# A recommendation tower on eight cores: a bias row spread by TensorE, field copies loaded row by row in one transfer, and the z2 products in column quarters

**Trace summary.** How to read it: one execution, slowest core, us unless ns; L and a number is a source line. 1 busy time by engine, 2 the same in 40 slices (tenths; PEclk the granted TensorE clock), 3 DMA queues, 4 the chain that set the end, 5 groups by cost and what they waited for, 6 DMA issues and landing times. The chain is left out here.

```text
span 110.5 us, 1730 instructions; the slowest of 8 cores (107.5 to 110.5 us)
## 1 busy us (share of the span) xinstructions
PE 97.5 (88%) x510; PEld 77.6 (70%) x510; DVE 72.6 (66%) x213; ACT 58.6 (53%) x191; POOL 78.8 (71%) x75
## 2 busy tenths in 40 slices
PE   4990896976679879996999999999999999989992
PEld 2430995754468657884888878888878887689990
DVE  4005775895297946877996698994599599850021
ACT  3102272943958704718845787655687778520121
POOL 2778888985068988888998798998989949820000
PEclk9999589999999999999999999999999999999999
DMA  2795969572582582100389999100150000000000
GB/s 31 134 263 143 305 119 276 118 177 37 70 225 51 67 217 44 8 6 25 28 186 231 309 406 369 74 3 0 30 174 0 6 3 0 0 0 6 0 0 0
DMA packets 7143, 11.44 MB, mean 104 GB/s; under 512 B 2729, under 2 KB 4368, under 8 KB 7134
## 3 DMA queue, kind: packets, MB, share of 16 engines
q1 hardware_dynamic: 6156, 10.99, 38.1%
q0 software_dynamic: 704, 0.17, 2.1%
q10 hardware_dynamic: 274, 0.17, 0.6%
HBM read 11.11 MB, written 0.22 MB: 102 GB/s over the span
## 5 line engine op out<-in xcount | busy, mean ns | idle before, releaser
L644 ACT ACTIVATE prod<-t_bank,x0t 128x128 f32<-128x128 f32 x152 | 43.3, 372 | 20.0 <-PE t_bank L489 19.3
L763 DVE SCALAR_TENSOR_TENSOR prod<-t_bank,x0t,prod 128x128 f32<-128x128 f32 x148 | 41.3, 342 | 12.2 <-ACT prod L644 7.4
L397 POOL TENSOR_TENSOR prod<-prod 128x512 f32<-128x512 f32 x27 | 37.5, 1390 | 5.2 <-DVE prod L771 1.5
L485 PE MATMUL t_bank<-w_hi,x_hi 128*128 128x512 f32 (+1 forms) x80 | 35.6, 446 | 4.7 <-issue 2.2
L489 PE MATMUL t_bank<-w_hi,x_lo 128*128 128x512 f32 (+1 forms) x80 | 31.1, 389 | 0.0
L486 PE MATMUL t_bank<-w_lo,x_hi 128*128 128x512 f32 (+1 forms) x80 | 30.9, 386 | 0.0
L412 POOL DMA_INDIRECT emb<-in_table,idx x22 | 24.8, 1128 | 5.9 <-issue 5.6
L485 PEld LDWEIGHTS t_bank<-w_hi,x_hi 128*128 128x128 f32 x80 | 15.1, 188 | 9.3 <-issue 2.8
L489 PEld LDWEIGHTS t_bank<-w_hi,x_lo 128*128 128x128 f32 x80 | 15.0, 188 | 3.5 <-issue 0.2
L461 PE MATMUL x_bank<-pair_sb,w_pair 117*128 117x144 f32 (+2 forms) x70 | 15.6, 341 | 1.5 <-DVE pair_sb L716 1.5
L486 PEld LDWEIGHTS t_bank<-w_lo,x_hi 128*128 128x128 f32 x80 | 15.1, 188 | 2.4
(11 more groups left out here) (93 smaller groups left out, 80.2 us busy)
## 6 DMA issues: line engine op xcount, KB each, us to landing
w_raw<-in_w SPq DMA_DIRECT2D x9, 256.0 KB
w_raw<-in_w SPq DMA_DIRECT2D x3, 640.0 KB, 10.7
pair_sb<-fields SPq DMA_DIRECT2D x6, 255.9 KB
pair_sb<-fields SPq DMA_DIRECT2D x3, 307.1 KB
pair_sb<-in_top SPq DMA_DIRECT2D x1, 768.0 KB, 10.6
w_raw<-in_w SPq DMA_DIRECT2D x1, 576.0 KB, 12.3
pair_sb<-in_top SPq DMA_DIRECT2D x1, 512.0 KB, 4.0
pair_sb<-fields SPq DMA_DIRECT2D x3, 153.6 KB
```

The costliest lines, as they stand in the source:

```text
L397: pool.tensor_tensor(a, a, b, ALU.add).then_inc(summed[t], 1)
L485: pe.matmul(acc, hi, w1_hi[:, cols], start=True, stop=False)
L644: scaled = act.activation(slot, t_bank[c % T_BANKS][:, u * H:(u + 1) * H], ACT.Copy, scale=x0t[:, t, j:j + 1])
L763: last = dve.scalar_tensor_tensor(unit, t_bank[c % T_BANKS][:, u * H:(u + 1) * H], x0t[:, t, j:j + 1], added, ALU.mult, ALU.add)
```

**Timings so far.**

| what | value |
|---|---|
| time, three executions | 112.72, 119.18, 119.18 us |
| profiled execution, time | 112.38 us |
| profiled execution, span of its slowest core (core 1) | 110.5 us |
| spans of the eight cores | 107.5 to 110.5 us |
| TensorE matmul busy | 97.5 us (88%) |
| VectorE busy | 72.6 us (66%) |
| ScalarE busy | 58.6 us (53%) |
| GpSimd busy | 78.8 us (71%) |

**Task.**

```python
def _cin_layer(X0, Xi, W, b):            # X0 (512, 39, 16), W (128, 39 * Fi)
    Wr = W.reshape(H, 39, Fi)
    return jnp.einsum('hjk,bjd,bkd->bhd', Wr, X0, Xi) + b[None, :, None]
X0 = e                                   # e: tbl_f[ids[:, f]] for 39 fields
Xi = X0
for W, b in Ws:                          # three layers of 128
    Xi = _cin_layer(X0, Xi, W, b)
    res.append(Xi.sum(axis=2))
z = jnp.concatenate(res, axis=1)         # (512, 384)
h = jnp.concatenate([z, dense_ctx], axis=1)
h = jnp.maximum(h @ W_top1 + b_top1, 0.0)   # 400 -> 512
h = jnp.maximum(h @ W_top2 + b_top2, 0.0)   # 512 -> 256
y = h @ W_top3                               # 256 -> 1
```

**Modification.**

- The bias b1 is loaded as one row, early; TensorE multiplies it by a column of ones into a bank, and ScalarE copies the result to `b1_sb`. It was a load broadcast to 128 partitions.
- The 117 rows of the first layer are ordered (field, copy) in place of (copy, field). So each of `first` and `pair_sb` is filled by one load of 117 rows in place of three loads of 39. The pair weights are loaded in this order, and VectorE rearranges the selection matrices.
- z2 is made for two groups of 32 samples, each on four column quarters of TensorE (32 partitions of a bank each). The first 24 products of group 0 stand ahead of the last G, the other 15 and all of group 1 behind it. Each group is copied and folded by itself.
- The last x2 is summed completely by VectorE (one more addition) and goes through one pass of products, in place of two passes that accumulate.
- The first top layer's products with z0 and the dense inputs are eight narrow ones (128 outputs by 64 samples), three outputs' worth ahead of the last G and one behind; they were four wide ones of 256 columns, a copy by ScalarE and four fold products.

Semaphore declarations and a few sizes are left out.

```diff
 SHORT_SUM = LAST - 1
-LAST_STEPS, EARLY_STEPS = 3, 4
+LAST_STEPS, EARLY_STEPS = 4, 4
 SUM_STEPS = [GROUPS + 1] * SHORT_SUM + [GROUPS] + [LAST_STEPS]
...
 FEATURES = 3
-Z2_PARTS = 2
+Z2_QUARTERS = 4
+Z2_GROUPS = 2
+Z2_SAMPLES = BC // Z2_GROUPS
+Z2_FIRST = 24
+LATE_FEATURES = 1
 WARM_UP = 6
...
 G_COPY_AT = G_AT
-FOLDS_BEFORE_G, FOLDS_AFTER_G = (0, 1), (2, 3)
...
         select_sb = sb("select_sb", [ROWS, SELECT_COLS])
+        first_select = sb("first_select", [ROWS, ROWS])
+        second_select = sb("second_select", [ROWS, COPIES * SECOND_FIELDS])
+        x0_rows = sb("x0_rows", [ROWS, F])
         thirds = sb("thirds", [ROWS, THIRDS, GATHERS[SELECTED] * D])
...
         b1_sb = sb("b1_sb", [P, H])
+        b1_row = sb("b1_row", [1, H])
+        ones_row = sb("ones_row", [1, P])
         w_pair_b = prod[0:ROWS, 1, 0:BLOCKS, :].rearrange("p b h -> p (b h)")
...
         dense = sb("dense", [P, BC])
-        fold_half = sb("fold_half", [P, Z2_PARTS, BC])
         z0 = sb("z0", [P, BC])
-        z2_parts = sb("z2_parts", [P, H])
+        z2_parts = sb("z2_parts", [P, Z2_GROUPS, H])
+        fold_quarter = sb("fold_quarter", [P, Z2_SAMPLES])
         z2 = sb("z2", [P, BC])
-        h1_parts = sb("h1_parts", [P, TOP1 // Z2_PARTS])
         h1 = sb("h1", [P, M1, BC])
...
         x0t_bank, x1_bank, g_bank = pb("x0t_bank"), pb("x1_bank"), pb("g_bank")
-        h1_parts_bank = x1_bank
-        h1_bank = [x1_bank, g_bank, t_bank[0], t_bank[1]]
-        z2_parts_bank, z2_bank, y_bank = x0t_bank, t_bank[2], x0t_bank
-        h2_bank = [t_bank[3], t_bank[4]]
+        h1_bank = [x1_bank, t_bank[3], t_bank[0], t_bank[1]]
+        z2_parts_bank, z2_bank, y_bank = [g_bank, x0t_bank], t_bank[2], x0t_bank
+        h2_bank = [g_bank, t_bank[4]]
...
             sp.dma_start(ids_sb[:, :], ids).then_inc(ids_loaded, 16)
-            sp.dma_start(w_pair[:, :], pair_a).then_inc(pair_w_loaded, 16)
-            sp.dma_start(w_pair_b, pair_b).then_inc(pair_w_loaded, 16)
+            sp.dma_start(b1_row[:, :], b1).then_inc(b1_loaded, 16)
+            sp.dma_start(w_pair[:, :], pair_a.rearrange("(i f) n -> f i n", i=COPIES)).then_inc(pair_w_loaded, 16)
+            sp.dma_start(w_pair_b, pair_b.rearrange("(i f) n -> f i n", i=COPIES)).then_inc(pair_w_loaded, 16)
             load_w1(0)
...
             load_w1(1, 2)
-            sp.dma_start(b1_sb[:, :], b1.to_broadcast([P, H])).then_inc(b1_loaded, 16)
...
                 dram, pitch = fields_dram[k].tensor, PITCH[k]
-                for i in range(COPIES):
-                    sp.dma_start(first[i * F:(i + 1) * F, part_cols(k)],
-                                 bass.AP(dram, i * BLOCKS * pitch, [[pitch, F], [1, WIDTH[k]]])).then_inc(first_loaded[k], 16)
+                sp.dma_start(first[:, part_cols(k)],
+                             bass.AP(dram, 0, [[pitch, F], [BLOCKS * pitch, COPIES], [1, WIDTH[k]]])).then_inc(first_loaded[k], 16)
...
                     sp.wait_ge(l0_mm, k - PAIR_RING + 1)
-                for i in range(COPIES):
-                    sp.dma_start(pair_sb[k % PAIR_RING][i * F:(i + 1) * F, 0:BLOCKS * pitch],
-                                 bass.AP(dram, REACH * pitch, [[pitch, F], [1, BLOCKS * pitch]])
-                                 ).then_inc(second_loaded[k], 16)
+                sp.dma_start(pair_sb[k % PAIR_RING][0:ROWS, 0:BLOCKS * pitch],
+                             bass.AP(dram, REACH * pitch, [[pitch, F], [0, COPIES], [1, BLOCKS * pitch]])
+                             ).then_inc(second_loaded[k], 16)
...
-            def select(bank, begin):
-                return pe.matmul(bank[0:ROWS, 0:WIDTH[SELECTED]], select_sb[:, begin:begin + ROWS],
+            def select(bank, rows):
+                return pe.matmul(bank[0:ROWS, 0:WIDTH[SELECTED]], rows,
                                  thirds[:, :, :].rearrange("p t x -> p (t x)"), start=True, stop=True)
...
                     pe.wait_ge(pair_ready[k], next(n + 1 for n, (_, end) in enumerate(PAIR_GROUPS) if b < end))
-                if b == 0 and k > 0:
-                    pe.wait_ge(z0_ready, k)
+                if b == 0:
+                    pe.wait_ge(*((z0_ready, k) if k > 0 else (b1_ready, 1)))
                 mm = pe.matmul(x1_bank[:, 0:WIDTH[k]], w_pair[:, b * H:(b + 1) * H], pairs[k][:, b, :],
...
                 else:
-                    pe.wait_ge(first_loaded[k], 16 * COPIES)
+                    pe.wait_ge(first_loaded[k], 16)
                 if t > 0:
...
                     pe.wait_ge(diag_ready, t)
-                pe.matmul(x0t_bank[:, 0:F], first[:, tile_cols(t)], ident[0:ROWS, :], start=True, stop=True).then_inc(x0t_mm, 1)
+                pe.matmul(x0t_bank[:, 0:F], first[:, tile_cols(t)], x0_rows[:, :], start=True, stop=True).then_inc(x0t_mm, 1)
...
             def g_product(step):
-                t = g_steps[step][0]
+                t, bank, begin, end = g_steps[step]
                 pe.wait_ge(summed[t], SUM_STEPS[t])
...
                     pe.wait_ge(g_act_copied, step)
-                g_pass(step, x2[:, t % X2_RING, :]).then_inc(g_mm, 1)
-            def g_pass(step, x2_part, start=True, stop=True):
-                t, bank, begin, end = g_steps[step]
-                return pe.matmul(bank[:, 0:(end - begin) * TB], x2_part,
-                                 diag[:, t % DIAG_RING, begin:end, :].rearrange("p j b -> p (j b)"), start=start, stop=stop)
+                pe.matmul(bank[:, 0:(end - begin) * TB], x2[:, t % X2_RING, :],
+                          diag[:, t % DIAG_RING, begin:end, :].rearrange("p j b -> p (j b)"), start=True, stop=True).then_inc(g_mm, 1)
...
             warm_up(WARM_UP)
-            pe.wait_ge(select_loaded, 16)
+            pe.wait_ge(ones_row_set, 1)
+            pe.wait_ge(b1_loaded, 16)
+            pe.matmul(x1_bank[:, 0:H], ones_row[:, :], b1_row[:, :], start=True, stop=True).then_inc(b1_mm, 1)
+            pe.wait_ge(selects_ready, 2)
             pe.wait_ge(thirds_ready, 1)
-            select(first_bank, 0).then_inc(first_selected, 1)
+            select(first_bank, first_select[:, :]).then_inc(first_selected, 1)
             for b in range(BLOCKS - 1):
-                select(second_bank[b], ROWS + b).then_inc(second_selected, 1)
+                select(second_bank[b], second_select[:, COPIES * b:COPIES * b + ROWS]).then_inc(second_selected, 1)
             pe.wait_ge(w_pair_ready, 1)
...
-            select(second_bank[BLOCKS - 1], ROWS + BLOCKS - 1).then_inc(second_selected, 1)
+            select(second_bank[BLOCKS - 1], second_select[:, COPIES * (BLOCKS - 1):]).then_inc(second_selected, 1)
             for b in range(1, BLOCKS):
                 layer0(SELECTED, b)
-            pe.wait_ge(small_loaded, 16)
+            pe.wait_ge(x0_rows_ready, 1)
             transpose_x0(0)
...
-            def first_layer_wide():
-                pe.wait_ge(tail_loaded, 16 * TAIL_LOADS)
-                pe.wait_ge(wt_loaded, 16 * WT_LOADS)
-                pe.wait_ge(z0_ready, PARTS + 1)
-                width = TOP1 // Z2_PARTS
-                halves = [(h1_parts_bank[h * BC:(h + 1) * BC, 0:width], slice(h * width, (h + 1) * width)) for h in range(Z2_PARTS)]
-                for out_half, cols in halves:
-                    pe.matmul(out_half, z0[:, :], wt1[:, 0, cols], start=True, stop=False)
-                for out_half, cols in halves:
-                    pe.matmul(out_half, dense[:, :], wt1_dense[:, cols], start=False, stop=True).then_inc(h1_parts_mm, 1)
-            def fold_first_layer(m):
-                if h1_bank[m] is g_bank:
-                    pe.wait_ge(g_act_copied, LAST - 1)
-                if h1_bank[m] in t_bank:
+            def first_layer_begun(m):
+                if h1_bank[m] is t_bank[3]:
+                    pe.wait_ge(g_act_copied, LAST + 1)
+                elif h1_bank[m] in t_bank:
                     pe.wait_ge(*scaled_before(TILES, t_bank.index(h1_bank[m])))
-                half, part = divmod(m, M1 // Z2_PARTS)
-                pe.matmul(h1_bank[m][:, 0:BC], h1_parts[:, part * P:(part + 1) * P], fold_half[:, half, :], start=True, stop=False)
+                first_layer(m, 0, z0[:, :], start=True)
+                pe.matmul(h1_bank[m][:, 0:BC], wt1_dense[:, m * P:(m + 1) * P], dense[:, :], start=False, stop=False)
+            def z2_products(group, begin, end):
+                if begin == 0:
+                    pe.wait_ge(g_act_copied, (LAST - 1, LAST + 2)[group])
+                for j in range(begin, end):
+                    for load, (first_of_load, _) in enumerate(W2_LOADS):
+                        if group == 0 and j == first_of_load:
+                            pe.wait_ge(w2_loaded[load], 16)
+                    part = j % Z2_QUARTERS
+                    samples = slice(group * Z2_SAMPLES, (group + 1) * Z2_SAMPLES)
+                    mm = pe.matmul(z2_parts_bank[group][part * Z2_SAMPLES:(part + 1) * Z2_SAMPLES, 0:H], G[:, j, samples],
```

(102 more changed lines are left out.)

**Predicted.** It took the front, where TensorE waits for data, and the serial chain behind the last T chunk as bounds. From the profiled 112.4 us, front -0.8 and tail +0.3 gave 111.9 us, within 109.0 to 118.0.

**After the run.** New time over old: 1.023, so slower.

| | before | change |
|---|---|---|
| median of 14 executions | 115.41 us (112.32 to 119.59) | 118.81 us (115.02 to 120.30) |
| ratio, disturbed executions left out | | 1.023, 95% interval 1.0145 to 1.0317 |
| profiled execution, time | 112.38 us | 115.02 us |
| profiled execution, slowest span | 110.5 us (core 1) | 113.2 us (core 3) |

Executions in which the cores of one die ran over 1% longer at a lower granted clock, or which took over 1.5% more than the fastest of their kernel, count as disturbed; the medians include them, the ratio does not. The interval lies above 1 and reaches to both sides of 1.02: slower, and whether by 2% isn't settled. It rests on two or three executions of the change.

The account below looks back on a forecast made before the run.

Parts of the forecast that it names:

- The front wins 0.8 us by the shorter issues.: Front, where TensorE waits for data: dropped fold copies and single loads of `first` and `pair_sb` take 0.8 us off.
- the bias row only as a possible delay: Front: the bias row ahead of the pair weights may delay them by about one issue.
- One issue takes 0.43 us.: Front: one issue each for `first` and `pair_sb`, estimated 0.43 us, replaces three loads taking 1.25 and 1.34 us.
- The idle of 0.88 us for the pair copies is mostly won back.: Front: VectorE idled 0.88 us for the loads' landing before the product TensorE awaits; single issues win back most.
- The tail loses 0.3 us at 35 ns a record.: Behind the last T chunk: z2 products at 35 ns win 0.8 us; addition, hand-over, narrow records and second fold outweigh it.
- The term for the narrow first-layer products behind the last G, 0.5 us: Tail: four narrow first-layer records moved behind G cost 0.5 us.
- The way to slower, 59 ns whatever the width, ends at 115.5 us.: z2 records stay at 59 ns: last G 1.3 us later, late records 6.4 us, 3.4 over forecast; slower by over 2%: 0.21.

Follow-up runs that it names:

- the new front alone: Kernel before with bias row spread by TensorE, rows by field and one load per field copy, old tail; median 115.37 us against 119.07 for the kernel before.
- the tail alone: Kernel before with z2 in quarters, narrow first-layer products and one pass for the last G, old bias and field loads; median 119.17 us.
- the single loads alone: Kernel before with new row order and single loads, bias still loaded broadcast; median 119.14 us, kernel before beside it 119.07.
- the first series: The first timed comparison of the kernel before with the change; medians of 14 executions 115.41 and 118.81 us.

**Why the forecast of no change (111.9 us) missed.**

**The main cause.** The time is the slowest of eight cores, and in nearly every execution of either kernel one core's front is held up by TensorE: its results reach their readers 2 to 12 us after the ends of their records while the engines that don't wait for it go on. That is called a stop here, and a long one where the core ends at 115 us or more, and with it the execution at 117.5 or more. With a long stop the execution took 119.2 us before and 119.1 with the change, without one 114.8 and 115.0 (medians over 45 and 28 executions). So within either group the change shows no gain. The two medians of 115.41 and 118.81 us differ because the kernel before had a long stop in 6 of its 14 executions and the change in 13 of 16 (the 14 timed ones and two more).

In the profiled execution of the change (115.02 us) the stopped core started T of the first tile at 20.2 us (the others at 16.3 to 17.8) and of the second at 34.3 (26.2 to 29.0), and ended at 113.2; the other seven ended at 105.0 to 107.7. What follows the second start is nearly the same for all: 78.6 to 78.9 us on the eight cores of the change, 79.1 to 80.7 on those of the kernel before. So the front decides which core is last, and by how much. With only the tail changed and the front left as it was, all four executions took 118.5 to 119.3 us, and a core with T started at 27.4 instead of 17 ended at 117.3. The ratio of 1.023 is of executions without a long stop: as far as the record shows, it sets before's of 112.3 to 113.5 us against the change's of 115.0 and 115.9, which had a core at 113.2 and 114.1; the spans of before are known for its profiled one alone (112.38 us, slowest core 110.5).

**Why the real gain doesn't reach the time.** The change takes 2.1 us off the median core (109.5 to 107.4). From the first start of T to the end, the eight cores of the kernel before needed 90.8 to 92.9 us, the seven of the change that didn't stop 88.5 to 90.5. But a core that had stopped for some 10 us needed as little with the old front, 89.3 to 90.1 us with only the tail or only the loads changed, as with the whole change, 89.4 to 90.0: during the stop the transfers of W1 and of the fields go on and land, and the waits that the change removes are gone without it. So the slowest core gains next to nothing from the front. Where nothing stopped, the gain is there: 111.12 against 112.44 us in the best execution of each on one chip.

**The steps of the prediction.** It added its terms to the time of one profiled execution (112.4 us), whose slowest core had no stop, and had no term for a stopped core. This is the step that failed: that execution was among the fastest of the kernel before, whose median over 14 was 115.41 us, and a sum made on a core without a stop says what that core gains, not what the slowest core shows. The prediction saw the spread of 112.72 to 119.18 us and put it into the upper end of the range, not into the likeliest case; and that end, 118.0, lay below the 119.18 us that two of the three executions had taken. The measured 118.81 us is a time that the kernel before had shown already. The terms themselves were small and partly wrong:

- *The front wins 0.8 us by the shorter issues.* The direction was right, the size and the cause were not. With the new front alone the four cores of the die that is rarely hit took 2.5 us less. The bias row alone, with three loads each as before, gave 1.7 of it; single loads and row order with the broadcast load kept gave nothing (0.5 more, within the scatter). The broadcast of the bias to 128 rows had stood ahead of a piece of W1 in the queue and taken 6.3 us to land; without it ScalarE split that piece at 18.1 instead of 20.0 us. The prediction counted the bias row only as a possible delay. Why bias row and single loads together gave some 0.8 us more than the bias row alone isn't shown, and the scatter is nearly as large.
- *One issue takes 0.43 us.* It took 0.80 to 0.83 us for 117 rows, against 1.15 to 1.34 for three of 39 rows. The saving per group is 0.4 to 0.5 us, not 0.8 or more.
- *The idle of 0.88 us for the pair copies is mostly won back.* It was not: the core compared here waited 1.87 us with the change and 1.08 before, and was still 1.0 us ahead at that point because the front as a whole had moved up.
- *The tail loses 0.3 us at 35 ns a record.* It won 0.4 to 0.5: from the start of the last T product to the end 15.3 to 15.4 us instead of 15.8 to 15.9, on all eight cores of each kernel. 78 records took 2.38 us, 30.5 ns each, and the extra addition took the forecast 0.29 us. The term for the narrow first-layer products behind the last G, 0.5 us, was right by itself, but two fold products of the kernel before (four records, 0.55 us) had stood there and went, and the sum left them out. The page "TensorE: Matmul & The Clock Gate" of the Trainium skill, in its part on packing small matmuls, says that matmuls with 32 output columns at different column tiles run concurrently; the trace agrees, as a record with half the columns took 30.5 instead of 59 ns with the same 128 moving columns.
- *The way to slower, 59 ns whatever the width, ends at 115.5 us.* It did not come. Its own sum is off too: 1.3 us of delay and 6.4 instead of 3.8 us for the late records are 3.9, not 3.4.

**What stays open.** Whether the change makes long stops more frequent. The record leans that way: it had them in 23 of 28 executions, the kernel before in 21 of 45, in each of three series the share was higher with the change, and if executions are independent, chance alone would favour it as much in under one case in a hundred. It had 35 of 224 cores stopped for long against 13 of 200. But no part was found that carries it: the tail alone had them in 4 of 4 and the single loads alone in 4 of 4, the new front alone in 2 of 6, on a chip where the kernel before had them in 5 of 7; the bias row alone in 1 of 4, on a chip where the kernel before had them in 10 of 24. The kernel before against itself gave a ratio of 1.01 with an interval of 0.992 to 1.028. What makes TensorE stop is open too. It isn't the warm-up: without it 10 of 32 cores of the kernel before and 4 of 32 of the change were at 112 us or more. Experiments on the load of TensorE in the front (its layer-0 products on fewer cores, or later) were not made.

**What to carry to other kernels.**

Where the metric is the slowest of several cores, look at the spans of all cores over many executions before forecasting: a median core that is several us ahead of the slowest says that the end is set by a disturbance, and a saving counts only if the disturbed core gets it too. Where the times fall into groups, count how often each group comes before reading a ratio of medians. A wait for data that a stalled core has already sat out cannot be saved there a second time. In a queue that feeds weights, ask what stands ahead of each piece: a bias spread over all partitions by a transfer of its own cost a core 1.7 us, more than the 0.8 us that the forecast expected of the whole front.

**What the runs showed of the hardware.**

- TensorE's results came later than the ends of its records on single cores, between 14 and 28 us after the start: VectorE took at 16.50 us a product whose record ended at 13.98, and without the warm-up at 27.22 us one whose record ended at 15.57, with GpSimd and the DMA going on. Records of matmuls alone don't show it; the idle of their readers, marked "remote", does. The Trainium skill's page "TensorE: Matmul & The Clock Gate", in the part on the HAM clock gate, says that the clock's trace events have been observed to be unreliable; a clock lower than the rows give would be one explanation of the gap of 2.5 us behind the record, and no run here shows it.
- Which cores are hit goes with the chip, not with the kernel: mostly cores 1 and 3 in the first series and on one chip, mostly cores 5 and 7 on the other, there with and without the change.
- Behind a stop the clock is low as well: with the tail alone, core 1's TensorE had no record from 17.4 to 27.2 us, and the granted clock was 0.50 from 22 to 30 us, so T of the first tile ran at half clock. With the change, core 3's 128x512 products took 0.63 us at 0.50 and mostly 0.39 to 0.40 us at 1.00.
- A third value of the granted clock, 0.81, came in the middle, where TensorE is full. In the profiled executions of before and change it is absent: from 30 to 95 us, with TensorE busy for 62 to 64 of 65 us, the granted clock was 1.00 on cores 3 and 4 of either. In the profiled execution of each of the nine later runs all four cores of one die had it for 6 to 12 us between 55 and 74 us, and always those of the die that the stops mostly spare; a 128x512 product took 0.43 us in it. In one execution of the change two cores had a mean of 0.82 and 0.83 over the whole span and ended at 115.7 and 116.5 us. The same page of the Trainium skill describes a current limit that takes a whole die to 13/16 of the clock once three of its cores run dense matmuls, and holds it while the load lasts. The level and the whole die agree with these rows; the duration doesn't, as TensorE was as full behind the 6 to 12 us, at 1.00.
- A load of 117 rows in one transfer took 0.80 to 0.83 us to issue, three of 39 rows 1.15 to 1.34 us in all, and the bias to 128 rows 0.43 us: the cost is not a constant per issue.
